# Reordering the prologue, the mixer's end and the FFN's low halves of a state-space layer

### What does this kernel compute?

```python
# mixer: 64 heads of 64, chunks of 64 tokens, B and C of 128
proj = h @ W_in.T
gate, h_BC, dt = proj[..., :INTER], proj[..., INTER:INTER + CONV_DIM], proj[..., INTER + CONV_DIM:]
...
h_BC = silu(conv(h_BC))
dt = clip(softplus(dt + dt_bias), 0)
Ac = -exp(A_log) * dt
L_tri = exp(segsum(Ac))
Gm = einsum('bclhn,bcshn->bclsh', Cc, Bc)
M = Gm * L_tri
Yd = einsum('bclsh,bcshp->bclhp', M, Hc)
...
yf = y * silu(gate)
h = layernorm(h + (norm_w * yf * rsqrt(mean(yf * yf) + EPS)) @ W_out.T)
h = layernorm(h + (silu(h @ w_gate.T) * (h @ w_up.T)) @ w_down.T)
```

### What does the change do?

Prologue: dt's four projections go to other banks, the transposes of dt come before any B or C projection, the softplus chain on VectorE has convolutions taken out of it, unit 0's two projections come ahead of the cumulative sums, all four decay turns follow at once, and GpSimd's second low half of a weight waits until the chain is packed. B and C use three banks instead of four. G is made for block 0 only before the first unit; block 1's product and copies come in the second unit (k = 1), those of blocks 2 and 3 in the third (k = 2). The first scan is issued ahead of the last two convolutions of B and C. Mixer's end: at k = UNITS - 1 the second accumulation and the variance of the first norm move behind the last scan. FFN: the low half of y moves from VectorE to GpSimd, and in the windows TensorE's turn of new tiles and its old-tile products are reordered.

```diff
@@ banks
-        pb = [po[0][:], po[1][:], y[:], trY[:, 1, :]]
+        pb = [po[0][:], po[1][:], y[:]]
+        pd = [y[:], trY[:, 1, :], po[0][:], po[1][:]]
+        pG = [trY[:, 1, :], po[0][:], po[1][:], po[0][:]]
-        pe_t = [ph[0][:], pg[:]]
+        pe_t = [trY[:, 1, :], trY[:, 0, :]]
@@ VectorE, prologue
             stt(vals["dt"], vals["un"], -1.0, vals["ex"], ALU.add, ALU.subtract).then_inc(dcs["d"], 1)
-            conv(1)
+            conv(0)
+            dve.wait_ge(dcs["x"], 5)
+            stt(vals["xb"], vals["xb"], 0.0, vals["ln"], ALU.max, ALU.add).then_inc(dcs["d"], 1)
             dve.wait_ge(dcs["x"], 6)
...
             dve.wait_ge(dcs["eT"], NT)
             nc.vector.memset(eT[:, :, :, :, 0], 0.0).then_inc(dcs["zero"], 1)
-            for n in range(5, 2 * NT):
+            unit_conv(0)
+            for n in range(3, 6):
                 conv(n)
+            take_products(0)
+            scan(0)
+            conv(6)
             for k in range(UNITS + 3):
...
                 if k == UNITS:
+                    accumulate(*products(UNITS - 1)[1])
+                    variance(mid, 0)
                     norm_scales(mid, 0)
...
+                if k == 1:
+                    take_products(1)
+                if k == 2:
+                    take_products(2)
+                    take_products(3)
...
                 for one_sum in sums[1:2]:
-                    accumulate(*one_sum)
+                    if k != UNITS - 1:
+                        accumulate(*one_sum)
...
-                if k == NORM_AT + 3:
-                    variance(mid, 0)
...
-                if f_there(k):
-                    low_y(k)
@@ GpSimd
             for j in range(2):
+                if j:
+                    pool.wait_ge(dcs["d"], PACKED)
...
+            f_split_w(1)
+            for k in range(FUNITS):
+                if f_split_at(k) < NM:
+                    f_split_w(f_split_at(k))
+                low_y(k)
@@ TensorE
-            pe.wait_ge(f["identr"], 1)
...
-            project_cells(0)
             for tb in range(NT):
                 pe.wait_ge(dcs["xT"], tb + 1)
...
-            for n in range(1, 6):
-                project_cells(n)
+            project_cells(0)
+            project_cells(1)
+            project_cells(2)
+            first_weights(pe, 0)
+            project(0, 0, input_bank(0)[:]).then_inc(s["Ah"], 1)
+            project(0, 1, pg[:]).then_inc(s["Ag"], 1)
             pe.wait_ge(dcs["d"], A_READY)
...
-                    if in_window and k % 2 == 1:
+                    if in_window and k % 2 == 1 and k > 1:
                         back(n + 2)
                     f_project(k, 0, pg[:]).then_inc(f["Ag"], 1)
+                    if k == 1:
+                        back(n + 2)
...
                     if in_window and k % 2 == 1:
+                        back(n + 3)
                         old(n + 6)
-                        back(n + 3)
```

More of the change, by code:

```diff
@@ L549, in cells_in @@
         def cells_in(n):
-            return pb[n % 4].rearrange("p (c h) -> p c h", c=2)
+            return pb[n % 3].rearrange("p (c h) -> p c h", c=2)
         def first_weights(eng, j):
@@ L756, in take, with silu_cells, unit_input, unit_gates @@
                                      bias=bpar[:, n % 2, 4:5], scale=bpar[:, n % 2, 3:4]).then_inc(bcs["cv0"], 1)
+            def silu_cells(n):
+                act.wait_ge(bcs["conv"], 3 * n + 3)
+                nc.scalar.activation(cells(n), cells(n), ACT.Silu).then_inc(bcs["bc"], 1)
+            def unit_input(k):
+                j = unit(k)[0]
+                act.wait_ge(s["Ah"], k + 1)
+                wait(act, s["conv"], 3 * k)
+                wait(act, s["hs"], k)
+                first_weights(act, j)
+                wait(act, s["par"], j - 1)
+                nc.scalar.activation(flat(cv[:]), input_bank(k)[:], ACT.Identity, bias=par[:, j % 4, 4:5],
+                                     scale=par[:, j % 4, 3:4]).then_inc(s["cv0"], 1)
+            def unit_gates(k):
+                act.wait_ge(s["conv"], 3 * k + 3)
+                wait(act, s["tr"], k - 1)
+                wait(act, s["y"], 3 * k - 3)
+                nc.scalar.activation(hs[:, k % 2, :], flat(cv[:]), ACT.Silu).then_inc(s["hs"], 1)
+                act.wait_ge(s["Ag"], k + 1)
+                nc.scalar.activation(sg[:, k % 2, :], pg[:], ACT.Silu).then_inc(s["sg"], 1)
             def decays_turned(tb):
@@ L768, in _ @@
                 act.wait_ge(dcs["pd"], tb + 1)
-                nc.scalar.activation(xT[:, tb], pb[(tb + 2) % 4][0:HEADS, :], ACT.Identity, bias=bias[:]).then_inc(dcs["xT"], 1)
+                nc.scalar.activation(xT[:, tb], pd[tb][0:HEADS, :], ACT.Identity, bias=bias[:]).then_inc(dcs["xT"], 1)
             act.wait_ge(bcs["in_par"], 16)
-            first_split_w(0)
-            take(0)
             for i in range(2):
@@ L775, in _ @@
                 nc.scalar.activation(vals["xb"][:, 8 * i:8 * i + 8, :], pm[i], ACT.Copy).then_inc(dcs["x"], 1)
-            take(1)
+            first_split_w(0)
             act.wait_ge(dcs["d"], 1)
             nc.scalar.activation(vals["ex"], vals["un"], ACT.Exp).then_inc(dcs["x"], 1)
-            take(2)
+            take(0)
             act.wait_ge(dcs["d"], 2)
@@ L783, in _ @@
             nc.scalar.activation(vals["z0"], vals["ln"], ACT.Exp, scale=-1.0).then_inc(dcs["x"], 1)
-            take(3)
+            take(1)
+            take(2)
             first_split_w(1)
-            take(4)
+            unit_input(0)
             act.wait_ge(dcs["d"], A_READY)
             nc.scalar.activation(vals["ex"], vals["a"], ACT.Exp).then_inc(dcs["x"], 1)
-            take(5)
             for n in range(2):
@@ L792, in _ @@
                 nc.scalar.activation(vals["z0"][:, 8 * n:8 * n + 8, :], pm[n], ACT.Exp).then_inc(dcs["x"], 1)
-            decays_turned(0)
-            decays_turned(1)
+            for tb in range(NT):
+                decays_turned(tb)
+            take(3)
+            silu_cells(0)
+            silu_cells(1)
+            unit_gates(0)
+            take(4)
+            take(5)
+            silu_cells(2)
+            silu_cells(3)
             take(6)
-            decays_turned(2)
-            decays_turned(3)
+            silu_cells(4)
             take(7)
-            for n in range(2 * NT):
-                act.wait_ge(bcs["conv"], 3 * n + 3)
-                nc.scalar.activation(cells(n), cells(n), ACT.Silu).then_inc(bcs["bc"], 1)
+            silu_cells(5)
             for k in range(UNITS + 2):
@@ L816, in _ @@
                     j, pair = unit(k)[0], k // PAIR
[L817 to L823, removed]
+                    if k:
+                        unit_input(k)
                     if split_at(k) < NJ:
@@ L834, in _ @@
                                              scale=par[:, j % 4, 5:6]).then_inc(s["wohi"], 1)
[L835 to L840, removed]
+                    if k:
+                        unit_gates(k)
+                    if k == 1:
+                        silu_cells(6)
+                        silu_cells(7)
                 if k == NORM_AT:
@@ L951, in multiply @@
                 tt(fy[:, k % 2], sg[:, k % 2], pu, ALU.mult).then_inc(f["y"], 1)
[L953 to L956, removed]
             def f_accumulate(odd, at, n, m):
@@ L991, in _, with scan, unit_conv, take_products @@
             by_head = lambda x: x.rearrange("p (t c) (j h) -> p j t c h", t=NT, h=2)
+            def scan(v):
+                j, tb = unit(v)
+                scales = dtz[:, j // 2 % 2, j % 2, :, tb, :]
+                dve.wait_ge(s["dtz"], 32 * (j // 2) + 32)
+                wait(dve, s["Z"], v)
+                nc.vector.tensor_copy(one[:, :, 0], scales[:, 1]).then_inc(s["one"], 1)
+                dve.wait_ge(s[f"dec{v % 2}"], 32 * (v // 2) + 32)
+                wait(dve, s["M"], v)
+                dve.wait_ge(s["one"], v + 1)
+                nc.vector.tensor_tensor_scan(Z[:].rearrange("p h c l -> p (h c l)"), dec[:, v % 2, :],
+                                             one[:].rearrange("p n l -> p (n l)"), 0.0, ALU.mult, ALU.add).then_inc(s["Z"], 1)
+            def unit_conv(k):
+                j = unit(k)[0]
+                dve.wait_ge(s["cv0"], k + 1)
+                projected = input_bank(k)[:].rearrange("p (c h) -> p c h", c=2)
+                for tap in range(3):
+                    late = 3 - tap
+                    if tap:
+                        dve.wait_ge(s["conv"], 3 * k + tap)
+                    stt(cv[:, :, late:], projected[:, :, 0:H - late], par[:, j % 4, tap:tap + 1], cv[:, :, late:],
+                        ALU.mult, ALU.add).then_inc(s["conv"], 1)
+            def take_products(n):
+                dve.wait_ge(bcs["G"], n + 1)
+                for q in range(2):
+                    rows = slice(64 * q, 64 * q + 64)
+                    nc.vector.tensor_copy(g.G[rows, CP * n:CP * n + CP, :],
```

(93 more changed lines are left out.)

### Where does the old version spend its time?

The page is one execution under the profiler, slowest core; times in us unless marked ns, Lnnn a source line. Parts: engine busy times, 40 slices in busy tenths (PEclk is TensorE's granted clock), DMA queues, the critical chain, the costliest instruction groups (busy, mean ns, idle before and its releaser), DMA issues.

```text
span 1986.9 us, 34399 instructions
## 1 busy us (share of the span) xinstructions
PE 1879.9 (95%) x13044; PEld 1509.8 (76%) x13044; DVE 1372.4 (69%) x2196; ACT 688.9 (35%) x1111; POOL 530.7 (27%) x371
## 2 busy tenths in 40 slices
PE   0678999999999999999999999999899999999998
PEld 0556777788778878778777878778778888888886
DVE  8958888788788887888888888888753333333335
ACT  1755333333333333343333333333342111211124
POOL 6741333333333333333333333332100000000000
PEclk9999999999999999999999999999899999999999
DMA  1622111111111111211211211111000001000102
GB/s 42 141 66 68 48 54 53 47 51 49 54 52 49 50 50 41 63 50 38 61 52 42 61 50 38 52 43 54 11 22 22 22 22 32 22 22 22 32 1 85
DMA packets 52017, 91.10 MB, mean 46 GB/s; under 512 B 15760, under 2 KB 16656, under 8 KB 51728
## 3 DMA queue, kind: packets, MB, share of 16 engines
q1 hardware_dynamic: 51856, 88.90, 15.2%
HBM read 74.72 MB, written 5.77 MB: 41 GB/s over the span
## 4 chain that ended last, share of the span: by engine, by line
PE 89%; DVE 3%; ACT 1%; issue 1%; POOL 0%; ACTq 0%; DVEq 0%
PE pg L420 27%; PE po L1354 19%; PE ph L420 17%; PE trY L420 9%; PE po L1408 9%; PE trY L1339 4%; PE trY L1313 3%; PE ph L1222 1%; DVE BC L988 1%; PE po L420 1%; PE y L420 0%; DVE cv L1054 0%; DVE hlo L943 0%; DVE ys L956 0%; PE trY L1233 0%
## 5 line engine op out<-in xcount | busy, mean ns | idle before, releaser
L1185 POOL TENSOR_TENSOR M<-Z,G 128x512 f32<-128x512 f32 x128 | 164.4, 1285 | 845.6 <-DVE Z L1035 845.6
L420 PE MATMUL pg<-hhi,whi 128*128 128x512 f32 x768 | 314.8, 410 | 3.1 <-DVE hlo L943 3.1
L420 PE MATMUL pg<-hhi,wlo 128*128 128x512 f32 x768 | 302.6, 394 | 0.0
L420 PE MATMUL pg<-hlo,whi 128*128 128x512 f32 x768 | 301.5, 393 | 0.0
L1054 DVE SCALAR_TENSOR_TENSOR cv<-ph,par_j,cv 128x506 f32<-128x506 f32 (+2 forms) x384 | 285.5, 743 | 10.5 <-ACT cv L822 1.4
L951 DVE TENSOR_TENSOR dec<-sg,trY 128x512 f32<-128x512 f32 x64 | 44.0, 688 | 277.1 <-PE trY L420 277.1
L420 PE MATMUL ph<-hhi,whi 128*128 128x512 f32 x512 | 201.6, 394 | 0.3 <-ACT eT L760 0.3
L420 PE MATMUL ph<-hhi,wlo 128*128 128x512 f32 x512 | 201.7, 394 | 0.0
L420 PE MATMUL ph<-hlo,whi 128*128 128x512 f32 x512 | 201.2, 393 | 0.0
L822 ACT ACTIVATE cv<-ph,par_j 128x512 f32<-128x512 f32 x128 | 99.7, 779 | 248.3 <-PE ph L420 248.2
L838 ACT ACTIVATE hs<-cv 128x512 f32<-128x512 f32 x128 | 80.8, 632 | 286.8 <-DVE cv L1054 286.8
(11 more groups left out here) (247 smaller groups left out, 3491.9 us busy)
## 6 DMA issues: line engine op xcount, KB each, us to landing
dec<-decay SPq DMA_DIRECT2D x256, 128.0 KB, 2.9
stage<-in_w_mix SPq DMA_DIRECT2D x32, 516.0 KB, 4.4
Vs<-V SPq DMA_DIRECT2D x64, 128.0 KB, 2.3
wost<-in_w_out SPq DMA_DIRECT2D x16, 512.0 KB, 4.0
stage<-in_w_ffn SPq DMA_DIRECT2D x16, 512.0 KB, 3.6
wost<-in_w_down SPq DMA_DIRECT2D x8, 512.0 KB, 3.7
out<-acc SPq DMA_DIRECT2D x3, 1024.0 KB, 4.2
x<-in_x SPq DMA_DIRECT2D x1, 1024.0 KB, 5.1
```

Of the source, the lines that this page charges most:

```text
L420: mm = nc.tensor.matmul(out, w_of(w, k), h_of(h, k), start=(k == 0 and n == 0), stop=(k == KE - 1 and n == 2))
L1185: tt(M[:], Z[:], g.G[:, CP * tb:CP * tb + CP, :].unsqueeze(1).to_broadcast([P, 2, CP, CHUNK]), ALU.mult).then_inc(s["M"], 1)
```

### How long did it take before?

| what | value |
|---|---|
| time, median of 3 | 1989.56 us (1988.97 to 1990.34) |
| profiled execution: its own time / its span | 1988.68 us / 1986.9 us |
| TensorE matmul busy | 1879.9 us (95% of the span) |
| VectorE / ScalarE / GpSimd busy | 1372.4 (69%) / 688.9 (35%) / 530.7 us (27%) |
| share of TensorE in the chain that ended last | 89% |
| TensorE waiting for the first phase's V (57.4 us) and its T (15.5 us in 25 waits) | before the part that is changed |
| one GpSimd pass over 128x512 (M) / one VectorE pass (FFN multiply) | 1285 ns / 688 ns |
| granted TensorE clock, mean | 0.992 |

### What was expected?

The prediction took TensorE, busy 95% of the span, to bound the kernel. Its terms, 7 (prologue) + 2 (mixer's end) + 5.5 (FFN windows) - 0.5 (tail) = 14 us, gave 1976 us, 8 times in 10 between 1968 and 1984.

### What happened to the run time?

Change in run time: -0.81%.

| what | before | after |
|---|---|---|
| time, median | 1989.53 us (1988.97 to 1990.34, 4 runs) | 1972.42 us (1972.35 to 1976.54, 4 runs) |
| ratio to before, 95% interval | | 0.9919 [0.9907, 0.9931] |
| span of the profiled execution | 1986.9 us | 1970.6 us |
| TensorE matmul busy | 1879.9 us | 1874.2 us |
| VectorE busy | 1372.4 us | 1343.3 us |

The kernel became 17 us faster. TensorE lost 16.3 us of span but only 5.7 us of busy time: the gain is idle time taken out, and some matmuls that had run slowly.

What follows compares the result with a forecast made beforehand.

Steps and rivals of the forecast that it cites:

- TensorE bounds the kernel, and only idle stretches can be won: Whole kernel: TensorE busy 95% of the span; only idling in three short stretches and the slower matmuls after can be won.
- Prologue, 7 us won by an earlier and shorter softplus chain and an earlier first scan: Prologue: 7 us won of the 10 that gaps and slow matmuls cost, from an earlier chain and earlier first scan.
- new gaps in dt's transposes and the decay turns: Prologue: losses set against the gain, about 1 us ahead of dt's last transposes and 2 us in the decay turns.
- nearly full here: Prologue: VectorE's work is only moved, and VectorE stays nearly full; no size given.
- holding GpSimd back saves about 2 us: Prologue, softplus chain: holding back GpSimd's subtraction, beside which one VectorE pass took 3.25 us, saves about 2 us.
- Mixer's end, 2 us won by an earlier last M: Mixer's end: last M about 1.5 us earlier, out of a 2.1 us wait; norm's root delays VectorE; 2 us won.
- First FFN units, 5.5 us won by TensorE's new order and by the low half of y on GpSimd: FFN windows: putting the projection first and the low half of y on GpSimd should win 5.5 us.
- The tail, 0.5 us given back by GpSimd's slower last pass: Very end of the kernel: GpSimd's slower pass, 1.3 against 0.7 us, gives back 0.5 us.
- The way to a slower kernel, GpSimd's 64 new passes holding VectorE up: Strongest way to a slower kernel: GpSimd's 64 new passes hold up VectorE; then about 1995 us, chance of slower 0.06.

### Why was the prediction right, and which of its steps failed?

The kernel fell from 1989.5 to 1972.4 us, ratio 0.9919 [0.9907, 0.9931]; the forecast was 1976 us (1968 to 1984). The main cause is the prologue: with the old prologue put back alone the kernel took 1983.9 us, and in the two traces 9 of the 16.3 us of span are won before the third mixer unit's Y (Y is the product of a unit on TensorE, and it waits for M, which GpSimd makes). The other cause is the first FFN units, 7.5 us.

- **TensorE bounds the kernel, and only idle stretches can be won.** Right. From the third to the last but one unit both traces show 1,189.99 us with TensorE busy throughout; nothing was won there although VectorE's and GpSimd's work around it moved.
- **Prologue, 7 us won by an earlier and shorter softplus chain and an earlier first scan.** Right in its mechanism, too small in size: 8.7 us, and 0.3 us because dt's projections no longer wait for ScalarE. Two things do it. The softplus chain ends at 152.3 us instead of 159.1, so TensorE's wait ahead of the cumulative sums falls from 4.5 to 1.2 us; with the chain's two convolutions back where they had been, the prologue took 5.7 us more. And the first scan no longer stands behind G's copies and the last convolutions; with these put back ahead of it the prologue took 3.8 us more. Both figures are good to 1 or 2 us, as the same changed prologue took 69.70 to 72.05 us in four traces. The prediction had set 3 us against this for new gaps in dt's transposes and the decay turns; the trace has one wait of 0.3 us there. The extra work in the second and third unit makes TensorE wait for M once, 1.0 us. VectorE, which the prediction called nearly full here, was busy for 52.7 of 79.9 us before and 53.1 of 71.1 us after.
- **Inside that term, "holding GpSimd back saves about 2 us" failed.** The late pass fell from 3.25 to 1.22 us, but GpSimd's first subtraction and memset now stand beside another pass of the same chain, which grew from 0.70 to 3.43 us. The chain gained from its earlier start (138.1 instead of 141.6 us; 2.5 us had been expected) and from losing a convolution and the waits around it, not from fewer collisions. How this pass falls in beside GpSimd is partly luck: in the trace of a kernel that differs from the changed one only in the FFN it took 1.68 us and GpSimd's memset 2.37 instead of 1.81; there the chain ended 1.5 us earlier, TensorE's wait ahead of the cumulative sums was gone, and the prologue took 69.70 us.
- **Mixer's end, 2 us won by an earlier last M.** This step failed: it won nothing. With the old end put back alone the kernel took 1973.3 us (0.9917 of before, the changed kernel 0.9919). M does come earlier (TensorE's wait 2.1 to 1.0 us), but the product behind the last Y waits for y, and y's rounding on ScalarE stands behind the norm's variance, its root and four scalings (2.93 us). That chain was there before and hardly came earlier (the scalings start 9.7 us after the last but one Y before, 9.5 after), so this product now waits 3.3 us. The prediction saw a delay of VectorE and priced it too low; it took M for what ended last, and for the last product y did.
- **First FFN units, 5.5 us won by TensorE's new order and by the low half of y on GpSimd.** Right in its mechanism, 7.5 us in size. With the low half of y put back on VectorE alone the stretch took 5.3 us more; with TensorE's old order put back alone, 2.6 us more. In the first units VectorE had waited for ScalarE's rounding before it could take the next tile's low half apart, and TensorE waited behind that.
- **The tail, 0.5 us given back by GpSimd's slower last pass.** Not there: the last 495.7 us are equal in both traces. GpSimd's last pass runs from 1953.25 to 1954.54 us, while TensorE is still in the products of the unit before (the last of them starts at 1954.12 us).
- **The way to a slower kernel, GpSimd's 64 new passes holding VectorE up.** It happens, and costs nothing here. VectorE's 16 passes that take the output weights' low halves apart grew from 0.69 us each to 1.29 and 1.15 us in the mean, and with the low half of y put back on VectorE they took 0.69 us again. But VectorE has room there (busy for 155 of the last 496 us), and although GpSimd is busy 84 us more, no stretch of the FFN became longer.

Worked out anew with the measured terms: 9.0 us for the prologue and its start, 0.2 us lost at the mixer's end, 7.5 us in the first FFN units, nothing at the tail, 16.3 us of span. The forecast had 14 us. That it came so close is partly luck: the 2 us that the mixer's end did not give stand against 2 us each by which the prologue and the first FFN units were set too small.

Not tried alone: transposing dt first, unit 0's projections ahead of the cumulative sums, and the held GpSimd subtraction.

### What carries over to other kernels?

Where one engine is full over nine tenths of the span, look for the few stretches in which it waits, and count the slower matmuls that may follow a wait along with it: with the chain's convolutions back, 2.8 of the 5.7 us that the prologue lost were such matmuls (the same cumulative sums took 2.08 us for two matmuls behind a wait of 4.4 us, 1.13 us behind one of 1.2 us). A pass that waits for another engine holds up everything behind it in its engine's list; moving such a pass to an idle engine can be worth more than its own duration (the low half of y takes 0.69 us on VectorE, and its first units became 5.3 us shorter without it). Work that is moved past one wait must be followed to the next one: at the mixer's end 1.1 us were won at M and lost again at y.

### What did the runs show of the hardware?

- A VectorE pass over SBUF data can stand until GpSimd is done. A 128x1024 pass that takes 0.70 us alone took 3.43 us beside GpSimd's subtraction and memset, another 3.25 instead of 1.22, one over 128x4 numbers 1.10 instead of 0.17, and 14 of 16 subtractions in the FFN about 1.3 instead of 0.69. Not every such pass is held: in the kernel before, one over 128x1024 at 141.59 us took its usual 1.23 us beside GpSimd's memset. The Trainium skill's page "Advanced Engine Details and Errata", section "GPSIMD Details", says that GpSimd shares a read and a write interface with VectorE and conflicts with two-port passes and passes with two SBUF inputs. The traces agree in that the held passes read and write SBUF alone; VectorE's passes that read PSUM in the FFN (0.69 us) were not longer with GpSimd's 64 passes there.
- The same code takes different times by TensorE's clock. From the last but one Y to the first FFN projection the changed code took 29.73, 30.82, 30.93, 31.05, 31.10 and 32.02 us in six traces, with a granted clock of 0.88, 0.89, 0.85, 0.83, 0.83 and 0.81 in that stretch (the 30.82 us, at 0.89, came from 1.0 us more of idle time); the mixer's steady units took 1,189.99 to 1,190.04 us in all of them. So a kernel whose only difference lies elsewhere may differ by 2 us here, and single parts had to be read from their own stretch. The Trainium skill's page "TensorE: Matmul & The Clock Gate", section "What's actually happening", says of a kernel's start that the number of slow matmuls varies from run to run of the same kernel. The six traces, one each of six kernels that share this code, differ in the same way (TensorE busy for 24.77 to 26.65 us with the same matmuls).
- Not every wait is followed by slow matmuls. At the mixer's end TensorE's wait of 3.3 us in the changed kernel was followed by matmuls at 0.39 us, a wait of 2.1 us in the kernel before by matmuls at 0.63 us, where 0.39 us is usual.
